# A two-layer graph network: own values transposed apart from the value product, the lone sort turn ahead of the last tiles, and loops that announce their closing branch

## The chip, the cores and the metric

The kernel runs on one core of a Trainium2 chip. The metric is the device time of one execution, from the first to the last instruction of the core with what lies around it, in microseconds.

## What is computed

Two layers of a graph network on 50000 nodes of 256 features and 75000 directed edges (25000 drawn, and one of each node to itself in addition):

```python
h = relu(layernorm(x))
h = batchnorm(h @ w1.T + b1) * gamma + beta
xw = (relu(h) @ w2.T + b2) @ w_gcn.T
x = x + segment_sum(xw[src] * dinv[src] * dinv[dst], dst) + b_gcn

h = relu(layernorm(x))
q, k, v = h @ Wq + bq, h @ Wk + bk, h @ Wv + bv      # 8 heads of 32, q scaled
s = sum(q[row] * k[col])                              # per edge and head
a = softmax of s over the edges of one row
x = x + segment_sum(a * v[col], row) @ Wo + bo
```

Batchnorm takes its mean and variance over all nodes, so the first layer is read in two passes.

## The kernel before

Nodes are worked in 98 tiles of 512, each as 128 partitions by 4 rows (`P`, `ROWS`, `TILE`); the 256 features are two halves (`KC`). The five engines run their own programs and meet at semaphores. There are four stages, each a `part` of its own.

**First stage** (146 to 676 us): layernorm and relu, transposes (`a_turn_ps`, L826), the product with w1 (`a_h_ps`, L835), ScalarE's evacuation (`h`, L783) and the store, while TensorE counts the edges by a histogram (L818).

**Second stage** (676 to 1245 us): batchnorm and relu (`hb`, L1067), one product with w2 and w_gcn multiplied out (`mix_ps`, L1098), VectorE's `mix` (L1173), ScalarE's `y_out` and `agg_out` (L1077, L1081) and their stores. Beside it the edges are sorted by their source with one-hots, prefix products and ranks, in takes of 16 columns. The tiles run in bodies of six; 13 bodies carry one take each (`body(b, True)`), three don't (`body(b, False)`), two tiles follow, and then one take runs alone (`for s in Fori(0, after)`, L1245 on VectorE). GpSimd writes every sorted column to memory with an indirect transfer (`put`, L1311); at the end SyncE loads the slots back (L1044), and VectorE makes the tables of the following stages from them (`absent` L1284, `slot_lane` L1289 to `sum_node` L1294).

**Projection stage** (1267 to 2448 us): the sums of gathered rows (`c_sum_ps`, L1685), x1 (`c_agg`, L1750), layernorm, transposes (L1673), and q, k, v as three f16 products of high and low parts (L1698).

**Attention stage** (2448 to 3607 us): per tile a softmax of the own edge and up to 8 further edges by node (`LAYERS`). A one-hot of the slots (`e_hot_h`, L2274) says which row of gathered values belongs to which node. TensorE turns it (L2212) and counts the prefix (L2216); it spreads q (L2240) and the scores (`e_layered`, product "seen", L2249), gets the attention of an edge (L2228), sums the values (`e_mean_ps`, L2200 with L2202, the own values, which ScalarE has scaled at L2175), and multiplies with Wo (`e_out_ps`, L2188, L2190). VectorE does `e_seen` (L2280) to `e_attention` (L2313), `e_counted` (L2319), `e_score`, `e_part_of` (L2336), `e_layered` (L2342) and the residual (`result`, L2266). GpSimd multiplies gathered values with their attention (L2122) and issues four gathers a tile (L2130). SyncE loads and stores.

What sets the order: `over_tiles` and `over_ring` unroll a software pipeline. `step` is called once per tile, `at(l)` is the tile l places back (or ahead, if negative), and the order of the `if at(...)` in `step` is that of the engine's queue. `over_ring` has six steps in a turn of its hardware loop (`RING`), `over_tiles` two, or four in the projection stage. `hold` and `wait_past` wait for a semaphore. Each engine runs its queue strictly in order.

## Time and profile before

| | us |
|---|---|
| median of 3 runs (lowest, highest) | 3610.21 (3609.66, 3615.55) |
| profiled execution, its own time | 3609.02 |
| its span | 3607.3 |
| busy in the span: TensorE / VectorE / ScalarE / GpSimd | 3174.1 / 2910.9 / 2664.3 / 1958.1 |
| preparation, first, second, projection, attention stage | 146, 530, 591, 1181, 1159 |

The busy times are of the whole span. The stages have different limits, so the rows below are of single stages. Where a row ends in brackets it names how long its engine stood idle before it, and which instruction ended the wait.

### The profile page before, as it was taken

To read this page: it belongs to the slowest core of one execution; us is meant where nothing else is said; L and a number is where in the kernel's file an instruction comes from. 1 tells how busy PE (TensorE), PEld (TensorE's weight loads), DVE (VectorE), ACT (ScalarE), POOL (GpSimd) and SP (SyncE) were. 2 spreads that over 40 slices of the span, in tenths; PEclk is the share of its full clock that TensorE was granted. 3 is DMA by queue.
4 is the path that set the end of the run, shared out by engine and by line. 5 is a ranking of instruction groups with operands and counts; after the bars stand their busy time and mean duration, and the time that the engine had idled before them with its cause. 6 is when DMAs were issued, how large, how long until landed. Compare 5 with 4: busy or idle time off the path is not lost. (4 is left out here: it accounts for less than half of the span.)

```text
span 3607.3 us, 83559 instructions
## 1 busy us (share of the span) xinstructions
PE 3174.1 (88%) x20978; PEld 2592.2 (72%) x20978; DVE 2910.9 (81%) x7964; ACT 2664.3 (74%) x7851; POOL 1958.1 (54%) x1649
## 2 busy tenths in 40 slices
PE   0399999699998359999999999965999999999998
PEld 0244444477776148888888888855999999999998
DVE  7788888677773448888888888866999999999996
ACT  0288888599999257777777777734888888888887
POOL 0244444055550367777777777725555555555552
PEclk6699999899999679999999999987999999999999
DMA  1255565488888268888888888846666666666663
GB/s 33 68 203 198 199 203 198 147 302 311 307 310 321 101 204 309 311 309 308 309 307 311 310 311 308 305 155 208 232 235 233 235 230 233 237 235 236 234 233 111
DMA packets 335120, 861.23 MB, mean 239 GB/s; under 512 B 97962, under 2 KB 152401, under 8 KB 322506
## 3 DMA queue, kind: packets, MB, share of 16 engines
q1 hardware_dynamic: 241082, 678.75, 52.9%
q0 software_dynamic: 65744, 78.93, 7.6%
q10 hardware_dynamic: 28224, 102.77, 7.0%
q8 instruction: 25, 0.41, 0.0%
q14 instruction: 45, 0.37, 0.0%
HBM read 521.95 MB, written 416.51 MB: 260 GB/s over the span
## 5 line engine op out<-in xcount | busy, mean ns | idle before, releaser
L2175 ACT ACTIVATE e_mine<-e_mine,e_attention 128x32 f32<-128x32 f32 x3136 | 684.8, 308 | 56.6 <-DVE e_attention L2313 56.2
L1698 PE MATMUL c_qkv_ps<-w_qkv_hi,c_ht_hi 128*128 128x256 f16 x2352 | 641.1, 273 | 0.0
L1698 PE MATMUL c_qkv_ps<-w_qkv_hi,c_ht_lo 128*128 128x256 f16 x2352 | 641.1, 273 | 0.0
L1698 PE MATMUL c_qkv_ps<-w_qkv_lo,c_ht_hi 128*128 128x256 f16 x2352 | 641.1, 273 | 0.0
L2130 POOL DMA_INDIRECT e_kv<-kv_table,e_near x392 | 420.9, 1074 | 127.9 <-issue 99.8
L1590 POOL DMA_INDIRECT c_got<-y_table,c_near x392 | 395.2, 1008 | 110.0 <-issue 93.9
L2122 POOL TENSOR_TENSOR e_kv<-e_kv,e_part_of 128x1024 f32<-128x1024 f32 x98 | 188.4, 1922 | 411.4 <-DVE e_part_of L2336 411.4
L2190 PE MATMUL e_out_ps<-w_out,e_mean_t 128*128 128x256 f32 x1568 | 392.8, 380 | 0.0
L835 PE MATMUL a_h_ps<-a_ht,w_t 128*128 128x512 f32 x784 | 361.8, 604 | 29.8 <-ACT h L783 29.5
L1098 PE MATMUL mix_ps<-w_mix,hb 128*128 128x256 f32 x1568 | 359.5, 383 | 26.9 <-ACT hb L1067 26.9
L765 POOL DMA_INDIRECT dst_slots<-dst_word,dst_goal x240 | 233.7, 974 | 268.0 <-ACT a_hn L801 196.3
L1098 PEld LDWEIGHTS mix_ps<-w_mix,hb 128*128 128x128 f32 x1568 | 297.3, 192 | 75.9 <-ACT hb L1067 33.8
L2200 PE MATMUL e_mean_ps<-e_hot,e_kv 128*128 128x128 f32 x1568 | 309.5, 279 | 4.7 <-issue 2.6
L2202 PE MATMUL e_mean_ps<-ident,e_mine 128*128 128x128 f32 x1568 | 303.9, 276 | 0.0
L2190 PEld LDWEIGHTS e_out_ps<-w_out,e_mean_t 128*128 128x128 f32 x1568 | 267.4, 191 | 44.4
L1583 POOL TENSOR_TENSOR c_x<-c_agg,c_x 128x1024 f32<-128x1024 f32 x98 | 231.2, 2359 | 123.8 <-ACT c_agg L1627 112.0
L1685 PE MATMUL c_sum_ps<-c_got,c_sum_hot 128*128 128x256 f32 x784 | 218.7, 403 | 74.5 <-DVE c_agg L1750 46.6
L835 PEld LDWEIGHTS a_h_ps<-a_ht,w_t 128*128 128x128 f32 x784 | 141.7, 191 | 192.7 <-issue 192.7
L1638 ACT ACTIVATE c_hn<-c_x,c_shift,c_rstd 128x256 f32<-128x256 f32 x392 | 203.4, 589 | 95.7 <-DVE c_shift L1773 95.7
L1311 POOL DMA_INDIRECT src_slots<-staged_word,staged_goal x224 | 224.1, 1000 | 91.4 <-issue 75.5
L1698 PEld LDWEIGHTS c_qkv_ps<-w_qkv_lo,c_ht_hi 128*128 128x128 f16 x2352 | 230.1, 98 | 36.6
L2200 PEld LDWEIGHTS e_mean_ps<-e_hot,e_kv 128*128 128x128 f32 x1568 | 246.2, 192 | 10.8 <-issue 3.7
(423 smaller groups left out, 8108.8 us busy)
## 6 DMA issues: line engine op xcount, KB each, us to landing
kv_table<-c_kv SPq DMA_DIRECT2D x98, 1024.0 KB, 6.7
h_table<-h ACTq DMA_DIRECT2D x98, 512.0 KB, 2.6
h<-h_table SPq DMA_DIRECT2D x98, 512.0 KB
y_table<-y_out ACTq DMA_DIRECT2D x98, 512.0 KB
agg_table<-agg_out SPq DMA_DIRECT2D x98, 512.0 KB
c_agg<-agg_table SPq DMA_DIRECT2D x98, 512.0 KB, 4.5
x_table<-c_x SPq DMA_DIRECT2D x98, 512.0 KB
q_table<-c_q SPq DMA_DIRECT2D x98, 512.0 KB, 4.2
```

What stands on the lines that cost most here:

```text
L765: nc.gpsimd.indirect_dma_start(out=dst_slots, out_offset=bass.IndirectOffsetOnAxis(ap=dst_goal[:, k:k + 1], axis=0), in_=dst_word[:, k:k + ...
L835: last = nc.tensor.matmul(h1_ps[:, oc * TILE:(oc + 1) * TILE], w1_t[:, kc, oc * P:(oc + 1) * P], ht[u][:, kc, :], start=kc == 0, stop=kc = ...
L1098: last = nc.tensor.matmul(mix_ps[u][:, j * D:(j + 1) * D], hb[u][:, kc, j * P:(j + 1) * P], w_mix[:, kc, :], start=kc == 0, stop=kc == KC - 1)
L1311: nc.gpsimd.indirect_dma_start(out=src_slots, out_offset=bass.IndirectOffsetOnAxis(ap=staged_goal[h][:, k:k + 1], axis=0), in_=staged_word ...
L1583: nc.gpsimd.tensor_tensor(x1[u][:, :, :], agg[w][:, :, :], xb[w][:, :, :], ALU.add).then_inc(x1_ready, 1)
L1590: nc.gpsimd.indirect_dma_start(out=got[w][:, j, :], out_offset=None, in_=y_table, in_offset=bass.IndirectOffsetOnAxis(ap=near[w][:, j:j + ...
L1698: last = nc.tensor.matmul(qkv_ps[n][:, j * D:(j + 1) * D], h[u][:, kc, j * P:(j + 1) * P], wt[:, kc, n * D:(n + 1) * D], start=m == 0, sto ...
L2130: nc.gpsimd.indirect_dma_start(out=kv[w][:, j, :], out_offset=None, in_=kv_table, in_offset=bass.IndirectOffsetOnAxis(ap=near[w][:, j:j + ...
L2175: last = nc.scalar.activation(of_head, of_head, ACT.Copy, scale=attention[u][:, j, h, 0:1])
L2190: last = nc.tensor.matmul(out_ps[:, j, :], mean_t[u][:, kc, row * P:(row + 1) * P], w_out[:, kc, :], start=False, stop=kc == KC - 1)
L2200: nc.tensor.matmul(mean_ps[kc][:, j * P:(j + 1) * P], kv[w][:, j, D + kc * P:D + (kc + 1) * P], hot[w][:, j, :], start=True, stop=False)
L2202: last = nc.tensor.matmul(mean_ps[kc][:, j * P:(j + 1) * P], mine[w][:, j, kc * P:(kc + 1) * P], ident[:, :], start=False, stop=True)
```

## The change

1. `over_tiles` and `over_ring` build their loops with `hint_back_edge=True`: one instruction at the top of each turn on each engine names the closing branch.
2. In the attention stage the node's own values no longer go through the value product's accumulation. `e_mean_ps` is one buffer for both halves; each half is four products, and then four transposes of the own values into the new `e_own_ps`. ScalarE copies `e_mean_ps`, and VectorE adds `e_own_ps` to the copy (`add_own`), twice per tile: one behind `e_attention`, one behind `e_layered`. TensorE's `mean` waits for one addition more.
3. The one-hot `e_hot_h` is made a tile ahead, in four pieces by `tensor_scalar` with a column of `slot_lane` (now f32), behind `e_attention`.
4. The first stage's pipeline gets one step deeper from the transposed copy on; GpSimd's puts there wait for one layernorm more.
5. In the second stage the take that runs alone goes ahead of the bodies without a take on TensorE and VectorE; GpSimd's puts of a take are a turn later, those of the last take wait for the outputs of tiles 87 to 94; VectorE's control values (`sort_both`) stand ahead of the last tiles.
6. In the projection stage the second `sums` stands behind `project(at(7), 2)`.

The diff, of which hunks that only shift a number of the pipeline are left out:

```diff
@@ -109,7 +109,7 @@
-with eng.Fori(head, last) as i:
+with eng.bass.Fori(head, last, engines=[eng.engine], hint_back_edge=True) as i:
...
@@ -248,7 +248,7 @@
-slot_lane = sb("slot_lane", [P, NT * ROWS], F16)
+slot_lane = sb("slot_lane", [P, NT * ROWS])
...
@@ -760,8 +760,11 @@
-if k % per_pair == 0 and k > 0:
-    pool.wait_ge(hn_ready[0], k // per_pair)
+pair, c = divmod(k, per_pair)
+if c == 0 and pair > 0:
+    pool.wait_ge(hn_ready[0], pair)
+if c == per_tile:
+    pool.wait_ge(hn_ready[1], pair + 1)
...
@@ -770,12 +773,12 @@
+if at(5) is not None:
+    i, u = at(5)
+    act.wait_ge(h1_ready[u], i + 1)
+    act.dma_start(h1_table[bass.ds((i * 2 + u) * P, P), :], h1[u][:, :, :].rearrange("p k c -> p (k c)")).then_inc(h1_stored[u], 16)
 if at(4) is not None:
     i, u = at(4)
-    act.wait_ge(h1_ready[u], i + 1)
-    act.dma_start(h1_table[bass.ds((i * 2 + u) * P, P), :], h1[u][:, :, :].rearrange("p k c -> p (k c)")).then_inc(h1_stored[u], 16)
-if at(3) is not None:
-    i, u = at(3)
...
@@ -826,8 +829,8 @@
-if at(2) is not None:
-    i, u = at(2)
+if at(3) is not None:
+    i, u = at(3)
...
@@ -851,7 +854,7 @@
-over_tiles(pe, plan, 2, step)
+over_tiles(pe, plan, 3, step)
...
@@ -1129,10 +1132,6 @@
-with pe.Fori(beside, plan.bodies) as b:
-    body(b, False)
-for t in range(plan.bodies * BODY, NT):
-    mix_tile(t // 2, t % 2)
...
@@ -1141,6 +1140,10 @@
+with pe.Fori(beside, plan.bodies) as b:
+    body(b, False)
+for t in range(plan.bodies * BODY, NT):
+    mix_tile(t // 2, t % 2)
...
@@ -1238,10 +1241,6 @@
-with dve.Fori(beside, plan.bodies) as b:
-    body(b, False)
-for t in range(plan.bodies * BODY - 1, NT):
-    mix_tile(t // 2, t % 2)
...
@@ -1256,18 +1255,20 @@
+with dve.Fori(beside, plan.bodies) as b:
+    body(b, False)
 dve.wait_ge(totals_ready, 2)
-v.tensor_copy(upto[:, :], prefix[0][:, 0:subtiles]).then_inc(tables, 1)
-done[0] += 1
 hold(dve, placed, takes * TAKEN + 1)
-dve.wait_ge(tables, done[0])
+v.tensor_copy(both[:, 1:2], dst_over[:, :])
+v.reduce_max(over[:, 1:2], degree[:, 0:subtiles], axis=AX.X)
+chain(v.tensor_copy(upto[:, :], prefix[0][:, 0:subtiles]))
 chain(v.tensor_tensor(upto[:, :], prefix[1][:, 0:subtiles], upto[:, :], ALU.add))
-v.reduce_max(over[:, 0:1], upto[:, :], axis=AX.X)
-chain(v.reduce_max(over[:, 1:2], degree[:, 0:subtiles], axis=AX.X))
+chain(v.reduce_max(over[:, 0:1], upto[:, :], axis=AX.X))
 v.tensor_scalar(over[:, 0:1], over[:, 0:1], float(P), None, ALU.is_gt)
 chain(v.tensor_scalar(over[:, 1:2], over[:, 1:2], float(LAYERS), None, ALU.is_gt))
-v.tensor_copy(both[:, 1:2], dst_over[:, :])
 v.tensor_tensor(both[:, 0:1], over[:, 0:1], over[:, 1:2], ALU.max).then_inc(over_ready, 1)
+for t in range(plan.bodies * BODY - 1, NT):
+    mix_tile(t // 2, t % 2)
...
@@ -1306,17 +1307,25 @@
-        if beside:
-            hold(pool, hot_ready_s, i * TAKEN + ((h + 1) * SLOTS + k + 1))
+        wait(i, h * SLOTS + k)
...
-put_by_src(0, 0, True)
+def a_turn_later(i, m):
+    hold(pool, hot_ready_s, i * TAKEN + (TAKEN + m + 1))
+def by_the_last_tiles(i, m):
+    turn, u = divmod(NT - TAKEN // 2 - 3 + m // 2, 2)
+    pool.wait_ge(y_ready[u], turn + 1)
 with pool.Fori(1, takes) as i:
-    put_by_src(i + -1, 1, True)
-    put_by_src(i, 0, True)
-put_by_src(takes + -1, 1, False)
+    for h in halves:
+        put_by_src(i + -1, h, a_turn_later)
+for h in halves:
+    put_by_src(takes + -1, h, by_the_last_tiles)
...
@@ -1710,10 +1719,10 @@
+if at(7) is not None:
+    project(at(7), 2)
 if at(3) is not None:
     sums(at(3), 1)
-if at(7) is not None:
-    project(at(7), 2)
...
@@ -2035,7 +2044,8 @@
-mean_ps = [part.enter_context(nc.psum_tensor(f"e_mean_ps{kc}", [P, TILE], F32)) for kc in range(KC)]
+mean_ps = part.enter_context(nc.psum_tensor("e_mean_ps", [P, TILE], F32))
+own_ps = part.enter_context(nc.psum_tensor("e_own_ps", [P, TILE], F32))
...
@@ -2164,7 +2175,7 @@
-nc.scalar.activation(mean_t[u][:, kc, :], mean_ps[kc][:, :], ACT.Copy).then_inc(mean_t_ready, 1)
+nc.scalar.activation(mean_t[u][:, kc, :], mean_ps[:, :], ACT.Copy).then_inc(mean_copied, 1)
...
@@ -2195,12 +2206,12 @@
-wait_past(pe, mean_t_ready, t * 2 + (kc - 1))
+wait_past(pe, mean_t_ready, t * 2 + kc)
 for j in range(ROWS):
-    nc.tensor.matmul(mean_ps[kc][:, j * P:(j + 1) * P], kv[w][:, j, D + kc * P:D + (kc + 1) * P], hot[w][:, j, :],
-                     start=True, stop=False)
-    last = nc.tensor.matmul(mean_ps[kc][:, j * P:(j + 1) * P], mine[w][:, j, kc * P:(kc + 1) * P],
-                            ident[:, :], start=False, stop=True)
+    nc.tensor.matmul(mean_ps[:, j * P:(j + 1) * P], kv[w][:, j, D + kc * P:D + (kc + 1) * P], hot[w][:, j, :],
+                     start=True, stop=True)
+for j in range(ROWS):
+    last = nc.tensor.transpose(own_ps[:, j * P:(j + 1) * P], mine[w][:, j, kc * P:(kc + 1) * P], ident[:, :])
...
@@ -2258,6 +2269,11 @@
+def add_own(at, kc):
+    t, u = ring_tile(at), at[1] % 2
+    dve.wait_ge(mean_copied, t * 2 + (kc + 1))
+    v.tensor_tensor(mean_t[u][:, kc, :], own_ps[:, :], mean_t[u][:, kc, :], ALU.add).then_inc(mean_t_ready, 1)
...
@@ -2266,14 +2282,6 @@
-if at(0) is not None:
-    t, s = ring_tile(at(0)), in_ring(at(0), SHORT)[0]
-    if not isinstance(t, int) or t >= SHORT:
-        hold(dve, hot_ready, t - (SHORT - 1))
-        hold(dve, prefix_ready, t - (SHORT - 1))
-    v.tensor_tensor(hot_h[s][:, :, :], lane[:, 0:P].unsqueeze(1).to_broadcast([P, ROWS, P]),
-                    slot_lane[:, bass.ds(t * ROWS, ROWS)].unsqueeze(2).to_broadcast([P, ROWS, P]),
-                    ALU.is_equal).then_inc(hot_h_ready, 1)
...
@@ -2312,6 +2320,16 @@
+if at(-1) is not None:
+    t, s = ring_tile(at(-1)), in_ring(at(-1), SHORT)[0]
+    if not isinstance(t, int) or t >= SHORT:
+        hold(dve, hot_ready, t - (SHORT - 1))
+        hold(dve, prefix_ready, t - (SHORT - 1))
+    for j in range(ROWS):
+        last = v.tensor_scalar(hot_h[s][:, j, :], lane[:, 0:P], slot_lane[:, bass.ds(t * ROWS + j, 1)], None, ALU.is_equal)
+    last.then_inc(hot_h_ready, 1)
+if at(3) is not None:
+    add_own(at(3), 0)
...
@@ -2341,10 +2359,12 @@
+    if at(3) is not None:
+        add_own(at(3), 1)
...
-over_ring(dve, NT, 0, 4, step)
+over_ring(dve, NT, 1, 4, step)
```

VectorE in the attention stage, one step before, from `e_layered` to the next `e_seen` (REGISTER_ALU and ISA are the queue's own instructions for waits; `e_x_4` is the residual):

```order
L2342 TENSOR_TENSOR e_layered<-e_score,e_layer 128x256
L2263 REGISTER_ALU
L2266 TENSOR_TENSOR e_x_4<-e_out_ps,e_x_4 128x512
L2274 ISA
L2274 TENSOR_TENSOR e_hot_h<-lane,slot_lane 128x512
L2280 ISA
L2280 TENSOR_TENSOR e_seen<-e_small_ps,absent 128x32x8
```

The same engine now, from `e_attention` to `e_counted`, and then the end of the step:

```order
L2321 TENSOR_TENSOR e_attention<-e_weight,e_inverse 128x288
L2329 ISA
L2329 TENSOR_SCALAR e_hot_h<-lane,slot_lane 128x128
...
L2274 REGISTER_ALU
L2275 TENSOR_TENSOR e_mean_t<-e_own_ps,e_mean_t 128x512
L2337 SCALAR_TENSOR_TENSOR e_counted,e_rank<-e_prefix_ps,e_hot_h 128x128 x4
...
L2360 TENSOR_TENSOR e_layered<-e_score,e_layer 128x256
L2274 REGISTER_ALU
L2275 TENSOR_TENSOR e_mean_t<-e_own_ps,e_mean_t 128x512
L2282 TENSOR_TENSOR e_x_3<-e_out_ps,e_x_3 128x512
```

The one-hot (four of its kind in a row) left the place between `e_layered` and `e_seen` and stands, with an addition, ahead of `e_counted`; an addition took its old place.

TensorE in the attention stage, the second half of the value product before (the pair stands four times):

```order
L2228 MATMUL e_small_ps<-e_attention,e_hot_t 128x64 x4
L2200 MATMUL e_mean_ps<-e_hot,e_kv 128x128
L2202 MATMUL e_mean_ps<-ident,e_mine 128x128
...
L2240 MATMUL e_q_ps<-e_q,e_hot_t 128x256 x4
L2249 MATMUL e_small_ps<-e_layered,e_hot 128x64 x4
```

and now:

```order
L2237 REGISTER_ALU
L2239 MATMUL e_small_ps<-e_attention,e_hot_t 128x64 x4
L1339 REGISTER_ALU
L2211 MATMUL e_mean_ps<-e_hot,e_kv 128x128 x4
L2214 MATMUL e_own_ps<-ident,e_mine 128x128 x4
```

The pairs are taken apart, and the own values' four go to a buffer of their own.

VectorE at the second stage's end before, from the loop without a take into the take that runs alone:

```order
L1173 TENSOR_TENSOR mix<-mix_ps,b_mix 128x1024
L1241 REGISTER_ALU
L1241 COMPARE_AND_BRANCH
L1173 TENSOR_TENSOR mix<-mix_ps,b_mix 128x1024 x3
L1245 UNCONDITIONAL_BRANCH
L1245 ISA
L1180 TENSOR_SCALAR sort_ints<-found 128x8
```

and now, from the take's last instruction to the last tiles:

```order
L1219 TENSOR_TENSOR src_goal<-sort_outside,sort_below 128x8
L1258 ISA
L1258 UNCONDITIONAL_BRANCH
...
L1258 COMPARE_AND_BRANCH
L298 ISA
L1262 COPY sort_both<-dst_over 128x1
...
L1269 TENSOR_TENSOR sort_both<-sort_over 128x1
L1176 TENSOR_TENSOR mix<-mix_ps,b_mix 128x1024 x3
L1273 TENSOR_SCALAR slow<-b_small 128x1
```

The take stands ahead of the loop without one (L1258), and the last three `mix` stand behind the control values.

## Rows read from the trace of the kernel before

In a timeline the columns are start (us), duration (us), engine, line, operation, output and inputs with shapes, the number of instructions, and in brackets the idle time before.

**Rows 1.** A stretch of the attention stage: PE, PEld, DVE, ACT, POOL busy; clock, DMA share, GB/s.

```profile
2600.00:3400.00 800.00, 800.00 (x5912) 742.66 (x5911) 727.13 (x1826) 675.48 (x2746) 438.83 (x354) 1.00 0.68 234
```

**Rows 2.** VectorE's timeline in one attention tile.

```profile
3011.17 0.42 DVE L2280 TENSOR_TENSOR e_seen<-e_small_ps,absent 128x256 f32<-128x256 f32 x1 [0.77 <-PE e_small_ps L2249]
...
3019.08 0.42 DVE L2342 TENSOR_TENSOR e_layered<-e_score,e_layer 128x256 f32<-128x256 f32 x1
3019.41 0.69 DVE L2266 TENSOR_TENSOR e_x<-e_out_ps,e_x 128x512 f32<-128x512 f32 x1
3020.01 1.80 DVE L2274 TENSOR_TENSOR e_hot_h<-lane,slot_lane 128x512 f16<-128x512 f16 x1
3022.40 0.42 DVE L2280 TENSOR_TENSOR e_seen<-e_small_ps,absent 128x256 f32<-128x256 f32 x1 [0.59 <-PE e_small_ps L2249]
```

**Rows 3.** The chain that ended last, in order of time.

```profile
2541.72 1.73 PE e_q_ps L2240 x8
2553.20 1.73 PE e_q_ps L2240 x8
...
2655.58 1.73 PE e_q_ps L2240 x8
```

**Rows 4.** TensorE's timeline in the projection stage.

```profile
1708.83 0.60 PE L1673 MATMUL c_turn_ps<-ident,c_hn 128*128 128x128 f32 x4
1709.27 0.27 PE L1698 MATMUL c_qkv_ps<-w_qkv_hi,c_ht_hi 128*128 128x256 f16 x1
...
1712.50 1.13 PE L1685 MATMUL c_sum_ps<-c_got,c_sum_hot 128*128 128x256 f32 x4 [0.45 <-DVE c_agg L1750]
```

**Rows 5.** ScalarE's timeline in the projection stage.

```profile
1710.80 2.08 ACT L1638 ACTIVATE c_hn<-c_x,c_shift,c_rstd 128x256 f32<-128x256 f32 x4 [0.97 <-DVE c_shift L1773]
```

**Rows 6.** TensorE's timeline in the same attention tile.

```profile
3009.77 1.00 PE L2249 MATMUL e_small_ps<-e_layered,e_hot 128*128 128x64 f32 x8
...
3013.00 0.38 PE L2200 MATMUL e_mean_ps<-e_hot,e_kv 128*128 128x128 f32 x2
3013.22 0.39 PE L2202 MATMUL e_mean_ps<-ident,e_mine 128*128 128x128 f32 x2
```

**Rows 7.** Line 2274 as a whole; shortest, median and longest in ns.

```profile
L2274 DVE TENSOR_TENSOR e_hot_h<-lane,slot_lane x98: 628/1801/2402, 2460.4 to 3554.2; 128x512 f16<-128x512 f16 x98
```

**Rows 8.** VectorE's timeline in the sort of the second stage.

```profile
690.45 0.24 DVE L1194 TENSOR_SCALAR sort_lane_hot<-lane,sort_fields 128x128 f16<-128x128 f16 x1
690.61 0.31 DVE L1193 TENSOR_SCALAR sort_hot<-lane,sort_subtile 128x392 f16<-128x392 f16 x1
```

**Rows 9.** GpSimd's timeline in the same attention tile.

```profile
3019.35 1.91 POOL L2122 TENSOR_TENSOR e_kv<-e_kv,e_part_of 128x1024 f32<-128x1024 f32 x1 [4.12 <-DVE e_part_of L2336]
```

**Rows 10.** VectorE's timeline at the second stage's end.

```profile
1190.85 1.23 DVE L1173 TENSOR_TENSOR mix<-mix_ps,b_mix 128x1024 f32<-128x1024 f32 x1 [1.97 <-ACT agg_out L1081]
...
1212.50 0.17 DVE L1216 TENSOR_TENSOR src_goal<-sort_outside,sort_below 128x8 f32 x1
...
1217.46 7.23 DVE L1284 TENSOR_SCALAR absent<-own_degree 128x392 bf16<-128x392 f32 x8
1240.07 0.57 DVE L1286 TENSOR_SCALAR slots_i<-slots 128x784 int32<-128x784 int32 x1 [15.38 <-DMA slots<-dst_slots]
...
1244.10 0.56 DVE L1294 SCALAR_TENSOR_TENSOR sum_node<-slots_vacant,slots_f 128x392 f32<-128x392 f32 x1
```

**Rows 11.** GpSimd's timeline at the second stage's end.

```profile
1218.06 6.75 POOL L1311 DMA_INDIRECT src_slots<-staged_word,staged_goal  x1 [0.30 <-issue]
```

**Rows 12.** ScalarE's timeline behind the last tile with a sort, and behind the last tile.

```profile
1097.42 1.69 ACT L1077 ACTIVATE y_out<-mix,dinv 128x256 f32<-128x256 f32 x4
...
1196.00 1.29 ACT L1081 ACTIVATE agg_out<-mix,own_scale 128x256 f32<-128x256 f32 x3
```

**Rows 13.** TensorE's timeline in the first stage: the first product, and one in the steady state.

```profile
157.05 5.72 PE L835 MATMUL a_h_ps<-a_ht,w_t 128*128 128x512 f32 x8
...
305.97 3.67 PE L835 MATMUL a_h_ps<-a_ht,w_t 128*128 128x512 f32 x8 [0.38 <-ACT h L783]
```

More of the change, by code:

```diff
@@ L138, in over_ring @@
     if last > head:
-        with eng.Fori(head, last) as i:
+        with eng.bass.Fori(head, last, engines=[eng.engine], hint_back_edge=True) as i:
             turn(i, False)
@@ L785, in step @@
                             last.then_inc(h1_ready[u], 1)
-                        if at(1) is not None:
-                            i, u = at(1)
+                        if at(2) is not None:
+                            i, u = at(2)
                             act.wait_ge(turned[u], i + 1)
@@ L803, in step @@
                             last.then_inc(hn_ready[u], 1)
-                    over_tiles(act, plan, 4, step)
+                    over_tiles(act, plan, 5, step)
                     for u in two:
@@ L882, in step @@
                                        std_ready[u], rstd_ready[u], shift_ready[u], i)
-                        if at(4) is not None:
-                            i, u = at(4)
+                        if at(5) is not None:
+                            i, u = at(5)
                             t2 = i * 2 + u
@@ L923, in _ @@
                     v.tensor_scalar(n_self[:, :], turn_ps[1][:, 0:NT * ROWS], uneven[:, 0:1], even[:, 0:1], ALU.mult, ALU.add).then_inc(all_taken, 1)
-                    over_tiles(dve, plan, 4, step)
+                    over_tiles(dve, plan, 5, step)
                     for u in two:
@@ L1298, in _, with put_by_src @@
                     beside, after, takes = load_takes(pool)
-                    def put_by_src(i, h, beside):
+                    def put_by_src(i, h, wait):
                         hold(pool, src_goals_ready, i * 2 + (h + 1))
@@ L2076, in build @@
             mean_t_ready = sem("e_mean_t_ready")
+            mean_copied = sem("e_mean_copied")
             product_ready = sem("e_product_ready")
```

## The prediction

> **What bounds the kernel now.** I read the busy shares of the attention stage first, then the timelines of single tiles, and at last the tail of the second stage. In the attention stage TensorE is busy for all of 800 us and VectorE for 727 [rows 1]. The reader is to see that "100% busy" says only that TensorE never waits: what a shorter TensorE is worth depends on which engine stands next. One attention tile lasts from one e_seen to the next, 3022.40 - 3011.17 = 11.23 us in this place [rows 2]; the chain of what ended last shows 11.38 as the usual tile ((2655.58 - 2553.20) / 9) [rows 3]. VectorE waits 0.59 us in the tile shown, for "seen", the last product [rows 2]. So its own work is 11.23 - 0.59 = 10.64 us: a close second. In the projection stage TensorE waits 0.45 us a tile for c_agg [rows 4], while ScalarE waits 0.97 us for VectorE's c_shift [rows 5]; VectorE in turn waits for ScalarE's rounded copy. That is a ring of VectorE and ScalarE, and TensorE follows it.
>
> **Attention: what TensorE saves.** A half of the value product is 16 passes: four values products and four products of the node's own values with the identity, two passes each. One kind stands 0.22 us from the next [rows 6], so 0.11 us a pass. The changed kernel keeps the 8 passes of values and puts 4 transposes for the other 8. Four f32 transposes take 1709.27 - 1708.83 = 0.44 us [rows 4]. Each half loses 0.44 us, a tile 0.88. TensorE alone would take 11.38 - 0.88 = 10.50 us.
>
> **Attention: what VectorE gets.** Two additions of 128x512 from PSUM and SBUF per tile. Their nearest row is the result's addition, of the same shape: it starts at 3019.41 and its successor at 3020.01, so 0.60 us each [rows 2], 1.20 in all. Out goes the one-hot of 128x512 in one piece, 1.80 us [rows 2, 7], and in come four of 128x128 with a column as the scalar. The sort has that form: it starts at 690.45 and what follows at 690.61, 0.16 us on [rows 8], so 0.64. Sum: 10.64 + 1.20 + 0.64 - 1.80 = 10.68 us.
>
> Why did the old one-hot take 1.80 when its shortest took 0.63 [rows 7]? GpSimd multiplies from 3019.35 to 3021.26 [rows 9]; the one-hot that began at 3020.01 ended at 3021.81, 0.55 us after GpSimd. It stood still while GpSimd had the memory. The new place is behind e_attention, when GpSimd issues gathers instead. For the new form the bounds are 0.64 and, if all four stand still behind one GpSimd instruction, the old 1.80. I take 0.64, the row of the same form. The Trainium skill, "SBUF — State Buffer", section "SBUF: two separate sides", says that a second pair of ports is an exclusive lock between VectorE and GpSimd, which tensor_tensor with two SBUF inputs contends for only with a reading GpSimd instruction, and tensor_scalar in its two-port modes with any. By that the new form may collide with a gather. A row here is like it: while "absent", a 16-bit tensor_scalar, ran for 7.23 us from 1217.46 [rows 10], a put of GpSimd took 6.75 us [rows 11] where the others take about 1. What such a collision costs VectorE is rival (e).
>
> **Attention: the ring that is left.** Not the sums of the engines decide, but this ring: VectorE's e_layered, then TensorE's "seen" of the same step, then VectorE's next e_seen. Before, e_layered ended 3019.08 + 0.42 - 3011.17 = 8.33 us into the step [rows 2], and TensorE came to "seen" only later. What is put ahead of e_layered now is 0.64 (one-hots) + 0.60 (first addition): it ends at 9.57. "Seen" started 3011.17 - 3009.77 = 1.40 us before e_seen [rows 2, 6]; with 0.06 us for the hand-over the step is 9.57 + 0.06 + 1.40 = 11.03 us. Behind e_layered VectorE has the second addition and a result left, 1.20 us in a gap of 1.46, so 0.26 us stay idle. TensorE's other chain binds less: the first addition is done at about 6.17, then the second half of the value product (12 passes, 1.32) and the query product (1.73, [rows 3]) end at 9.2. I add 0.05 us for brushes with GpSimd: 11.08 us, 0.30 less than 11.38. Times 95 of the 98 tiles (the rest are filling and emptying): **-28.5 us**. The bounds are 0 (a new wait takes all) and 0.69 a tile (VectorE never waits), -65.5 us.
>
> **Second stage: the last sort turn.** Before, the sort turn without a product beside it begins when the last mix ends, 1190.85 + 1.23 = 1192.08; its last instruction stands at 1212.50, the tables come later and the last is done at 1244.10 + 0.56 = 1244.66 [rows 10]. That tail is 52.6 us; in it VectorE waits 15.38 us for the slots, which wait for GpSimd's puts. Afterwards the turn runs 20 tiles earlier and its 16 puts go beside those tiles. The tail that is left: control values from the sum to "absent" 1.8 us and "absent" 7.2, 9.0 in all; beside them the slots, which can't be loaded before the last store is issued (ScalarE's last output ends at 1196.00 + 1.29 [rows 12], 5.2 us behind the last mix) and land 3.4 to 6.3 us later, 8.6 to 11.5; then the tables as before, 1244.66 - 1240.07 = 4.6. I take 11.1 + 4.6 = 15.7 (13.7 to 17.5), the late landing, as two stores of 512 KB go just ahead.
>
> The turn isn't free where it goes. TensorE and VectorE do nothing else for 1212.50 - 1192.08 = 20.4 us, and ScalarE, which bounds these tiles, has nothing in hand after its next input (its first output behind the boundary stands at 1097.42 [rows 12], right behind that input). Less some 1.2 us, since loads for which it waits there will have arrived, the pause costs 19.2 us. Sum: 15.7 + 19.2 - 52.6 = -17.7, taken as **-17.5 us** (-12 to -22). GpSimd's puts a turn later lie beside other work.
>
> **First stage.** In the steady state the cycle is product, ScalarE's evacuation, next product (the one at 305.97 waits 0.38 us for ScalarE's h [rows 13]); its length isn't touched by the depth. The first product, at 157.05 now [rows 13], starts behind the transposes of one more tile, half a cycle or so later: **+3 us** (0 to +5).
>
> **Projection stage.** The second half sums move behind the last third of the projection. TensorE's 0.45 us for c_agg [rows 4] goes, but the ring of VectorE and ScalarE [rows 5] keeps its length, and TensorE waits elsewhere: **0**, bounds 0 and -0.45 x 94 = -42 us.
>
> **Branch hints.** One instruction more per turn and engine. One start in six of the attention loop is 2553.20 - 2541.72 = 11.48 instead of 11.38 [rows 3], so a turn's branch costs 0.1 us, and the 15 turns 1.6 us. **0**, -1.6 at most.
>
> **The sum** against the profiled execution's 3609.0 us (the median of the runs is 1.2 above it): 3609.0 + 3 - 17.5 - 28.5 + 0 + 0 = **3566.0 us**. Against the median it would be 1.2 us more.
>
> **The rivals.** (a) The attention stage gains all that VectorE's sum allows: 10.69 us a tile, -65.5, 3528.5. For it: no wait of TensorE in the trace speaks for the ring. Against: the new e_seen reads what "seen" writes. (b) The new waits (ScalarE's copy, VectorE's addition, then the next half product in the same buffer) take it all: 11.38, 3594.5. For it: a hand-over between three engines twice a tile. Against: the slack of some 0.3 us in TensorE's other chain above. (c) The projection stage was TensorE's after all: 3566 - 42 = 3524. (d) The last sort turn frees nothing, the pause being as long as the tail saved: 3583.5. It is also the case of a change that doesn't do what it says there. (e) The slower side, one mechanism: the small one-hots on VectorE stand still behind GpSimd's gathers. They are ahead of e_layered, so the whole wait goes into the ring. With 1.80 us instead of 0.64 the step is 11.08 + 1.16 = 12.24, +0.86 x 95 = +82: 3609 + 3 - 17.5 + 82 = 3676. It makes the kernel slower from 0.45 us a tile on (43 us of gain over 95 tiles). For it: "absent" and the put [rows 10, 11]; against: the sort's 0.16 us [rows 8].
>
> **How the numbers follow.** Forecast 0.50; (a) 0.13; (b) 0.14; (c) 0.07; (d) 0.07; (e) 0.09. The range 3527 to 3598 holds the forecast, (a), (b) and (d), 0.84, and leaves out (c) and (e). About 0.2%, 7 us, is what a measurement can tell from no change. Faster: the forecast, (a), (c), (d) and half of (b), 0.84. Same: the half of (b) that meets a smaller gain in the second stage, 0.07. Slower: (e), 0.09.
>
> **What would show it.** In the changed profile: values products 0.22 us apart and transposes 0.11; e_seen starts 11.08 apart, with VectorE's idle before it near 0.3 and TensorE waiting ahead of "seen" for e_layered; e_hot_h in four pieces 0.16 apart; the projection's tile as before with TensorE's wait moved; the distance from the last mix to the last table near 16 us; ScalarE idle some 19 us once near the 78th tile of the second stage. The forecast is wrong if e_hot_h lasts 0.5 us and more a piece, or if VectorE idles ahead of its additions.

## The result, and the profile after

Eight executions of the changed kernel have a median of 3584.75 us (3580.40 to 3590.09), eight of the kernel before 3610.58 us. The ratio is 0.9926 with a 95% interval from 0.9915 to 0.9937: 26 us faster, inside the stated range of 3527 to 3598, and 19 us short of the forecast of 3566. The profiled execution took 3584.07 us with a span of 3582.2 us, 25.1 less than before.

The page after (busy us, share of the span, instructions), and the first line of its chain:

```profile
span 3582.2 us, 83256 instructions
PE 3133.2 (87%) x20194; PEld 2494.2 (70%) x20194; DVE 2940.5 (82%) x8454; ACT 2647.1 (74%) x7851; POOL 1928.8 (54%) x1649
DVE 24%; issue 6%; DVEq 1%; PE 1%; ACT 0%; DMA 0%; POOL 0%; POOLq 0%; ACTq 0%
```

The chain of what ended last was TensorE's before; now it is VectorE's, with 6% of the span in which an engine stood still for no reason that the profile shows ("issue"). The stretch of the attention stage that [rows 1] gives, after:

```profile
2600.00:3400.00 800.00, 788.78 (x5449) 685.47 (x5447) 753.98 (x2227) 684.41 (x2794) 425.78 (x359) 1.00 0.69 239
```

TensorE is no longer busy throughout (789 of 800 us) and VectorE rose from 727 to 754. The two bounds have met.

Stage by stage, from the starts of the last ScalarE evacuation of the first stage, the last table (`sum_node`), the last raw score (`c_raw`) and the end of the span:

| stretch | before | after | difference | predicted |
|---|---|---|---|---|
| start to the first stage's last `h` | 672.6 | 669.8 | -2.8 | +3 |
| to the last table | 571.5 | 552.4 | -19.1 | -17.5 |
| to the last raw score | 1156.9 | 1164.1 | +7.2 | 0 |
| to the end | 1206.3 | 1195.9 | -10.4 | -28.5 |

So two stages came near the forecast or better, and two lost 25 us against it.

**Attention.** VectorE's timeline of one tile, after, against [rows 2]:

```profile
3011.13 0.42 DVE L2288 TENSOR_TENSOR e_seen<-e_small_ps,absent 128x256 f32<-128x256 f32 x1 [0.21 <-PE e_small_ps L2260]
...
3014.97 0.32 DVE L2315 TENSOR_SCALAR e_total<-e_total 128x32 f32<-128x32 f32 x1
3015.32 0.35 DVE L2317 RECIPROCAL e_inverse<-e_total 128x32 f32<-128x32 f32 x1
3015.80 0.46 DVE L2321 TENSOR_TENSOR e_attention<-e_weight,e_inverse 128x288 f32<-128x288 f32 x1
3016.19 0.74 DVE L2329 TENSOR_SCALAR e_hot_h<-lane,slot_lane 128x128 f16<-128x128 f16 x4
3016.84 0.69 DVE L2275 TENSOR_TENSOR e_mean_t<-e_own_ps,e_mean_t 128x512 f32<-128x512 f32 x1
...
3020.43 0.41 DVE L2360 TENSOR_TENSOR e_layered<-e_score,e_layer 128x256 f32<-128x256 f32 x1
3020.76 0.68 DVE L2275 TENSOR_TENSOR e_mean_t<-e_own_ps,e_mean_t 128x512 f32<-128x512 f32 x1
3021.36 0.68 DVE L2282 TENSOR_TENSOR e_x<-e_out_ps,e_x 128x512 f32<-128x512 f32 x1
3022.25 0.42 DVE L2288 TENSOR_TENSOR e_seen<-e_small_ps,absent 128x256 f32<-128x256 f32 x1 [0.21 <-PE e_small_ps L2260]
```

and TensorE's, against [rows 6]:

```profile
3013.11 1.05 PE L2211 MATMUL e_mean_ps<-e_hot,e_kv 128*128 128x128 f32 x8
3014.00 0.60 PE L2214 MATMUL e_own_ps<-ident,e_mine 128*128 128x128 f32 x4
3014.47 0.27 PE L2199 MATMUL e_out_ps<-b_out,all_b 128*128 128x256 bf16 x1
...
3017.59 1.16 PE L2211 MATMUL e_mean_ps<-e_hot,e_kv 128*128 128x128 f32 x8 [0.16 <-DVE e_mean_t L2275]
...
3020.90 1.10 PE L2260 MATMUL e_small_ps<-e_layered,e_hot 128*128 128x64 f32 x8
```

The reader is to see the ring that was forecast: e_layered ends at 3020.84, "seen" starts 0.06 us later, at 3020.90, and e_seen 1.35 us after that. The tile is 3022.25 - 3011.13 = 11.12 us (11.08 forecast), VectorE idles 0.21 (0.26 forecast), the four one-hots take 0.65 (0.64), an addition 0.61 (0.60), the half value product 3014.47 - 3013.11 = 1.36 (1.32). e_layered ends 9.71 us into the step where 9.57 was forecast; 0.12 of these 0.14 us are in `e_total` at 3014.97, which takes 0.32 us where the one in the tile read before took 0.20.

But the other tiles of a turn of six are longer. Six e_seen starts stand 2698.91 - 2631.95 = 66.96 us apart, 11.16 a tile. And behind the last turn of the loop the starts stand 13.86 and 12.48 us apart. ScalarE shows where it begins, in the one row there with a long idle time that no other engine ended:

```profile
3466.22 3.29 ACT L2186 ACTIVATE e_mine<-e_mine,e_attention 128x32 f32<-128x32 f32 x15 [3.40 <-issue]
```

**Projection.** In the steady loop the tiles are to 0.01 us what they were: 87 raw scores (`c_raw`) keep their distance of 20.8 to 20.9 us from those before. The wait of TensorE moved, as forecast, from the sums ([rows 4]) to the transposes:

```profile
1519.59 0.66 PE L1682 MATMUL c_turn_ps<-ident,c_hn 128*128 128x128 f32 x4 [0.45 <-DVE c_ht_lo L1751]
```

Then, at the loop's exit, one step took 15.32 us instead of 10.90 and the next 12.26 instead of 10.89. TensorE, between two pairs of transposes:

```profile
2284.37 0.38 PE L1682 MATMUL c_turn_ps<-ident,c_hn 128*128 128x128 f32 x2
2291.01 0.69 PE L1682 MATMUL c_turn_ps<-ident,c_hn 128*128 128x128 f32 x2 [6.25 <-issue]
```

6.25 us of "issue": the profile shows nothing for which TensorE waited. From the first to the last raw score the stage takes 6.2 us more than before; these are 6.2 of the 7.2 us that it lost.

**Second stage.** ScalarE in the pause for the sort turn, and VectorE's tail, against [rows 10]:

```profile
1098.94 1.29 ACT L1084 ACTIVATE agg_out<-mix,own_scale 128x256 f32<-128x256 f32 x3
1118.91 1.52 ACT L1070 ACTIVATE hb<-h,bn_shift,bn_scale 128x512 f32<-128x512 f32 x2 [18.68 <-PE mix_ps L1101]
```

```profile
1207.93 1.23 DVE L1176 TENSOR_TENSOR mix<-mix_ps,b_mix 128x1024 f32<-128x1024 f32 x1 [1.96 <-ACT agg_out L1084]
...
1210.72 7.11 DVE L1285 TENSOR_SCALAR absent<-own_degree 128x392 bf16<-128x392 f32 x8
1218.19 0.57 DVE L1287 TENSOR_SCALAR slots_i<-slots 128x784 int32<-128x784 int32 x1 [0.35 <-DMA slots<-dst_slots]
...
1222.22 0.56 DVE L1295 SCALAR_TENSOR_TENSOR sum_node<-slots_vacant,slots_f 128x392 f32<-128x392 f32 x1
```

ScalarE idles 18.68 us (19.2 forecast); the tail from the last mix's end to the last table's is 1222.78 - 1209.16 = 13.6 us (15.7 forecast), since the slots had landed when `absent` was done but for 0.35 us.

**First stage.** The first product, the steady state, and what it waits for, against [rows 13]:

```profile
160.99 5.28 PE L838 MATMUL a_h_ps<-a_ht,w_t 128*128 128x512 f32 x8
```

```profile
406.45 3.67 PE L838 MATMUL a_h_ps<-a_ht,w_t 128*128 128x512 f32 x8 [0.38 <-ACT h L786]
...
411.57 3.67 PE L838 MATMUL a_h_ps<-a_ht,w_t 128*128 128x512 f32 x8
```

The first product is 3.9 us later (3 forecast). But every second product now follows the transposes without a wait: the evacuations stand 5.26 and 5.12 us apart by turns, where both were 5.26. That is 0.07 us a tile, 6.9 in all, where nothing was forecast.

### The profile page after: what moved, and what is told of

It reads as the page before. It is cut to its first block and busy times, and to the rows that moved or that the text cites. A ratio compares the mean times of both kernels' runs of the same rounds, so it can differ in the third digit from the quotient of the medians.

```text
span 3582.2 us, 83256 instructions
## 1 busy us (share of the span) xinstructions
PE 3133.2 (87%) x20194; PEld 2494.2 (70%) x20194; DVE 2940.5 (82%) x8454; ACT 2647.1 (74%) x7851; POOL 1928.8 (54%) x1649
## 5 line engine op out<-in xcount | busy, mean ns | idle before, releaser
L2141 POOL DMA_INDIRECT e_kv<-kv_table,e_near x392 | 395.7, 1009 | 128.3 <-issue 99.7
L1584 POOL TENSOR_TENSOR c_qk<-c_q,c_kv 128x1024 f32<-128x1024 f32 x98 | 232.7, 2374 | 37.6 <-DVE c_kv L1744 35.5
L1744 DVE SCALAR_TENSOR_TENSOR c_kv<-c_qkv_ps,unscale,b_qkv 128x1024 f32<-128x1024 f32 x196 | 249.5, 1274 | 3.1 <-PE c_qkv_ps L1707 3.1
L1707 PEld LDWEIGHTS c_qkv_ps<-w_qkv_hi,c_ht_lo 128*128 128x128 f16 x2352 | 230.5, 98 | 27.1
L1707 PEld LDWEIGHTS c_qkv_ps<-w_qkv_hi,c_ht_hi 128*128 128x128 f16 x2352 | 230.6, 98 | 24.9
```

What stands on the lines that cost most here:

```text
L1584: nc.gpsimd.tensor_tensor(qk[u][:, :, :], qb[w][:, :, :], kv[w][:, :, 0, :], ALU.mult).then_inc(qk_ready, 1)
L1707: last = nc.tensor.matmul(qkv_ps[n][:, j * D:(j + 1) * D], h[u][:, kc, j * P:(j + 1) * P], wt[:, kc, n * D:(n + 1) * D], start=m == 0, sto ...
L1744: v.scalar_tensor_tensor(goes, qkv_ps[n][:, :].rearrange("p (j d) -> p j d", j=ROWS), unscale[:, 0:1], b_qkv[:, n * D:(n + 1) * D].unsquee ...
L2141: nc.gpsimd.indirect_dma_start(out=kv[w][:, j, :], out_offset=None, in_=kv_table, in_offset=bass.IndirectOffsetOnAxis(ap=near[w][:, j:j + ...
```

## The experiments

All are ratios to runs of the kernel before in the same series. For the attention stage the table has two numbers from each trace: the time of a turn of six tiles in its steady loop (the mean of 12 turns), and the time from the first to the last e_seen.

| kernel | median us | ratio (95%) | turn of six | first to last e_seen |
|---|---|---|---|---|
| before | 3610.6 | 1 | 68.25 | 1101.1 |
| changed | 3584.75 | 0.9926 (0.9915, 0.9937) | 66.93 | 1088.5 |
| e1_no_hints | 3592.26 | 0.9954 (0.9938, 0.9971) | 68.62 | 1103.4 |
| e2_hints_alone | 3619.53 | 1.0029 (1.0017, 1.0040) | 68.26 | 1106.1 |
| e3_hints_two_tile | 3583.49 | 0.9925 (0.9909, 0.9942) | 68.34 | 1100.9 |
| e4_layered_first | 3554.62 | 0.9848 (0.9832, 0.9865) | 65.19 | 1061.1 |
| e5_one_hot_undone | 3606.71 | 0.9991 (0.9982, 1.0001) | 68.42 | 1109.0 |
| e6_own_undone | 3600.43 | 0.9975 (0.9966, 0.9985) | 68.25 | 1105.8 |
| e7_best | 3547.41 | 0.9828 (0.9811, 0.9844) | 65.20 | 1061.4 |
| e8_three_undone | 3601.00 | 0.9977 (0.9967, 0.9986) | 66.91 | 1085.4 |
| e9_hint_vector | 3545.16 | 0.9818 (0.9802, 0.9834) | 65.19 | 1054.7 |
| e10_not_scalar | 3543.59 | 0.9815 (0.9799, 0.9831) | 65.20 | 1054.5 |
| e11_one_hots_late | 3650.21 | 1.0109 (1.0092, 1.0126) | 71.67 | 1160.4 |

**The announcement, three runs.** All of it off (e1), alone on the kernel before (e2), and on the changed kernel only in the loops of two tiles a turn (e3):

```diff
# e1_no_hints, in over_tiles and over_ring
-with eng.bass.Fori(head, last, engines=[eng.engine], hint_back_edge=True) as i:
+with eng.Fori(head, last) as i:
# e3_hints_two_tile, in over_tiles (over_ring as in e1)
+with eng.bass.Fori(head, last, engines=[eng.engine], hint_back_edge=slots == 2) as i:
```

> The changed kernel with both loop helpers back to plain loops, all else kept. Theory 1 (an announced back edge is free inside the loop but dear at its exit): in the changed kernel the projection tile behind the loop came 15.3 instead of 10.9 us after its forerunner, in the attention stage 13.9 and 12.5 instead of 11.2 and 11.4. Without the announcement these go, -6.2 us in the projection stage and -3.5 to -5 in the attention stage, and the attention loop pays 0.1 us a turn again (+1.6). The first stage tells a second thing: its tile fell from 5.26 to 5.26 and 5.12 by turns; if that is the announcement's (one back edge per two tiles), it goes back to 5.26, +6.9 us; if it is the deeper pipeline's, it stays. So -7 to -10 us (3575 to 3578) if it is the depth, about -1 to -3 (3582 to 3584) if it is the announcement. Theory 2 (the announcement is free everywhere, the losses at the exits come from the longer straight code of the changed kernel): the exits stay as slow, the total within 2 us.

> The kernel before with the announcement alone. Theory 1 (free inside, dear at the exit): the projection stage longer by 6 us at its exit, the attention stage by 3 to 5 and shorter by 1.6 inside; with the first stage's gain of 6.9 if that is the announcement's: 3610.6 + 6 + 4 - 1.6 - 6.9 = 3612, without it 3619. Theory 2 (no cost at exits): 3602 to 3610.

> The changed kernel with the announcement only in the loops of two tiles a turn (first and second stage), plain loops in the projection and attention stages. Theory 1: -6.2 us in the projection stage, -3.5 to -5 at the attention loop's exit, +1.6 inside it, the first stage unchanged: 3584.8 - 9 = 3575 to 3577. Theory 2: the same as the changed kernel within 2 us.

Theory 1 was right on the exits and wrong on the loop. The exits: the time from the first to the last raw score of the projection stage is 1054.9 us in e1 and 1060.6 in the changed kernel; alone on the kernel before the announcement makes 1060.0 of 1054.4. So it costs 5.6 to 5.7 us there. But e1 is not faster than the changed kernel, it is 7.5 us slower. VectorE in e1, at a turn's end in the attention stage:

```profile
2566.36 0.68 DVE L2282 TENSOR_TENSOR e_x<-e_out_ps,e_x 128x512 f32<-128x512 f32 x1
2568.65 0.42 DVE L2288 TENSOR_TENSOR e_seen<-e_small_ps,absent 128x256 f32<-128x256 f32 x1 [1.62 <-issue]
```

It waited for no other engine. In its steady loop the turn takes 68.62 us in e1 and 68.34 in e3 instead of 66.93; the attention loop's code is the same in both, so their difference is one of executions. The loop has 15 turns and 14 back edges (the traces show 14 such stops), so 1.4 to 1.7 us each are 20 to 24 us. Plain code at the exit gives back 7.5: the last eight distances between e_seen starts add up to 94.3 us in the changed kernel and to 86.8 in e1 and e3. Without the announcement the changed kernel's attention stage isn't faster than the one before (1103.4 and 1100.9 against 1101.1 us).

Why did the plain loop of the kernel before not cost this? VectorE's waits between 2600 and 3400 us, before and in e1 (in total, times, longest):

```profile
DVE e_seen L2280 <- PE e_small_ps L2249: 46.3, 71, 0.8
```

```profile
DVE e_seen L2288 <- issue: 19.2, 12, 1.8
```

VectorE never stood still for more than 0.8 us there, always for TensorE: no stop of 1.6 us was hidden in it. The DMA queues of the same 800 us tell the difference (packets, MB, share), before and in e1:

```profile
q1 hardware_dynamic: 78112, 150.26, 53.7%
q0 software_dynamic: 22405, 37.00, 14.5%
```

```profile
q1 hardware_dynamic: 77267, 149.08, 52.8%
q0 software_dynamic: 22379, 36.96, 14.3%
q14 instruction: 58, 0.48, 0.2%
```

The plain attention loop of the kernel before moved no instructions at all; that of the changed kernel moves five packets a turn (58 in e1, 59 in e3), and with the announcement none. So the announcement does away with transfers that the changed kernel itself brought in. VectorE's turn grew from 156 to 186 busy instructions (1826 and 2227 in 800 us); whether the length or the place of the code in memory brings the transfers, no run separates. In e2 the announcement bought nothing inside the loop (68.26 us a turn, 68.25 without), since there was nothing to buy; it costs 5 us at the exit.

The first stage's second finding is decided too: without the announcement its evacuations run from 164.4 to 667.9, 503.5 us, as in the changed kernel (503.5), so its gain is the depth's. In e3 the gain at the exits and the loss in the turns cancelled, and the expected -9 didn't come.

The Trainium skill, "Runtime: NRT & Kernel Launch", section "Instruction fetch mechanics", says that a taken branch whose target is outside the two pages held forces a fetch before execution goes on. The 1.62 us of VectorE in e1, with five instruction packets a turn, agree with that. The stops behind the announced loops may be like it, seen from the other side: there the code that isn't looped to has to be fetched. That reading of the exit is argued from where the idle time stands, not shown: one instruction packet falls into TensorE's stop (2288 to 2290 us), but in e1 one comes at the same place, and nothing stops. That the announcement brings the stop is shown (e1, e3).

**The order in the ring.**

```diff
@@ e4_layered_first, VectorE's step
-v.reduce_sum(part_of[s]...).then_inc(part_ready, 1)      # ahead of e_layered
 v.tensor_tensor(layered[u]...).then_inc(layered_ready, 1)
+v.reduce_sum(part_of[s]...).then_inc(part_ready, 1)
```

> The changed kernel with VectorE's e_part_of (0.34 us) put behind e_layered instead of ahead of it. It tests the ring e_layered, seen, e_seen, which was read from the changed kernel's tile: e_layered ends 9.7 us into the step, e_seen starts 1.4 us later, VectorE idles 0.21 us. Ring theory: e_layered comes 0.34 us earlier, the ring is 10.8 us, VectorE's own sum of 10.9 us becomes the bound, so the tile falls from 11.16 by 0.2 us (VectorE's idle before e_seen near 0), 90 tiles: -15 to -19 us, 3566 to 3570. Rival (VectorE's own sum is the bound already and the 0.21 us is the unavoidable hand-over): within 3 us of the changed kernel. Slower if GpSimd's product, which starts 0.34 us later, meets the other instructions worse.

The ring theory holds. The median fell by 30 us, more than the 15 to 19 expected: the turn is 65.19 instead of 66.93 us, 0.29 a tile, and VectorE idles noticeably ahead of e_seen only at one of six tiles (0.22 us, and no longer for TensorE). The first and last e_seen, in the changed kernel and in e4:

```profile
L2288 DVE TENSOR_TENSOR e_seen<-e_small_ps,absent x98: 412/424/425, 2463.1 to 3551.6; 128x256 f32<-128x256 f32 x98
L2288 DVE TENSOR_TENSOR e_seen<-e_small_ps,absent x98: 411/424/426, 2468.4 to 3529.5; 128x256 f32<-128x256 f32 x98
```

VectorE's own sum is the bound then, 65.19 / 6 = 10.87 us a tile, as expected (10.9). TensorE is close behind: it is busy for 793 of the 800 us from 2600 on, which leaves it 0.09 us a tile.

**Its two parts, each undone.**

```diff
# e5_one_hot_undone: the one-hot of before, at the step's head
-for j in range(ROWS):
-    last = v.tensor_scalar(hot_h[s][:, j, :], lane[:, 0:P], slot_lane[:, bass.ds(t * ROWS + j, 1)], None, ALU.is_equal)
+v.tensor_tensor(hot_h[s][:, :, :], lane[...].to_broadcast([P, ROWS, P]), slot_lane[...].to_broadcast([P, ROWS, P]), ALU.is_equal)
# e6_own_undone: pairs in one buffer, no add_own, mean_t_ready from ScalarE's copy
```

> The changed kernel with the one-hot of the attention stage back as one tensor_tensor at the step's head (f16 column), the own values still apart. VectorE's sum by the rows: 10.64 + 1.20 = 11.84 us a tile and no gap left, against 11.16 now: +0.68 to 0.75 us x 95 = +65 to 71 us, 3649 to 3656, slower than the kernel before. If instead GpSimd's product makes the old one-hot shorter in its new surroundings (0.63 us alone), the tile is 11.1 and the time that of the changed kernel.

> The changed kernel with the own values back in the value product (no additions), the new one-hots kept. Theory: TensorE is the bound again at 11.36 to 11.38 us a tile with VectorE idle about 1.9 us; the back edge is announced, so no 11.49 among them: +0.21 us x 95 = +20 us to the changed kernel, 3603 to 3606. Rival (the four small one-hots ahead of e_layered are what holds the changed kernel at 11.16): the tile would stay below 11.2.

e6 is as expected in the tile (11.375 us, VectorE idle 1.5 to 1.8), and about 3 us lower in all. e5 is not: the tile is 11.40 us, not 11.84. The old one-hot in it, and GpSimd beside it:

```profile
3000.68 0.98 DVE L2290 TENSOR_TENSOR e_hot_h<-lane,slot_lane 128x512 f16<-128x512 f16 x1
3001.58 0.41 DVE L2296 TENSOR_TENSOR e_seen<-e_small_ps,absent 128x256 f32<-128x256 f32 x1
```

```profile
2999.20 1.91 POOL L2133 TENSOR_TENSOR e_kv<-e_kv,e_part_of 128x1024 f32<-128x1024 f32 x1 [4.13 <-DVE e_part_of L2354]
```

It is 0.98 us long here and ended at 3001.66, 0.55 us after GpSimd's product (3001.11), exactly as in the kernel before, where it was 1.80 long [rows 2, 9]. Its end is set by GpSimd; how long it "takes" is only how early VectorE comes to it. This holds for all 70 one-hots between 2600 and 3400 us in both kernels (0.54 to 0.55 us behind the product). Of the 1.80 us of the kernel before at least 0.82 were spare time, and the part undone cost 22 us, not 65.

**The first three stages undone.**

```diff
# e8_three_undone: first stage's depth, second stage's sort turn, order of the half sums as before
```

> The changed kernel with parts 4 to 6 undone (first stage's depth, second stage's sort turn, order of the half sums); announcement and attention stage as changed. The stages follow one another, so each is read by itself. Expected from the two traces: the first stage back to 5.26 us a tile at both parities and 3 us longer in all; the second stage's last mix some 17 us earlier but the tail 52 us again, +19 us; the projection stage at 11.12 and 11.18 as it is. Sum +22 us: 3605 to 3608. If instead the attention stage's start or the clock carried part of the gain: less than 3600.

Stages are read by themselves. First stage: 161.5 to 671.4, 509.9 us for 97 tiles, 5.26 each. Second: last `h` to last table 568.7 us against 552.4, so the sort turn's move is worth 16 us. Over all traces this stretch is 567.6 to 571.5 us in the three kernels with the old order (before, e2, e8) and 551.0 to 554.7 in the ten with the new one, again 16 us between the means. Projection: first to last raw score 1060.7 us against 1060.6, so the moved half sums are worth nothing. The total of 3601.0 is 16 us above the changed kernel and 4 below what was expected, 3 of which are in the attention stage (1085.4 us).

**A better version, and where the exit costs.** e7 has the order of e4, plain loops in `over_tiles`, the announcement in `over_ring`; e9 and e10 keep it there for VectorE alone, and for all but ScalarE.

```diff
# over_ring: e9_hint_vector, then e10_not_scalar
+with eng.bass.Fori(head, last, engines=[eng.engine], hint_back_edge=(lead, lag) == (1, 4)) as i:
+with eng.bass.Fori(head, last, engines=[eng.engine], hint_back_edge=(lead, lag) != (3, 3)) as i:
```

> The changed kernel with e_part_of behind e_layered, and the announcement kept only in the attention stage's six-tile loop. From the runs so far: 3554.6 for the first alone; plain loops give back 5.7 us at the projection loop's exit and 1.9 us at the first stage's start: 3547. If the announcement in the first stage or the projection stage did something useful elsewhere: 3552 or more.

> e7_best with the announcement on VectorE's attention loop alone. In the trace of e7_best ScalarE stands 3.1 us without a reason behind its loop (issue), and TensorE and VectorE wait for it; in e1_no_hints the only idle time at a turn's end that nothing explains is VectorE's 1.6 us. Theory: a back edge costs where the engine has no slack (VectorE alone), the exit costs where it is announced and the engine is next to bound (ScalarE). So the turns stay at 65.2 us and the exit loses 3 to 5 us less: 3543 to 3545. Rival (the exit's loss is VectorE's): 3547.

> e7_best with the announcement on all engines' attention loops but ScalarE's. By the same theory the same 3543 to 3545; if TensorE's or GpSimd's back edge matters in the turns, this one is faster than e9_hint_vector.

e7 came out as forecast, 3547.4 us. In e9 and e10 the turn is the same as in e7, and at the loop's exit the starts stay 10.7 to 10.8 us apart where e7 has 13.5 and 12.3: the stretch of e_seen is 6.7 and 6.9 us shorter than in e7. From the last raw score to the end it is less, 4.0 and 5.7 us, as the first e_seen comes 2.7 and 2.8 us later behind the last raw score (75.8 and 75.9 us against 73.1; the other traces have 74.7 to 79.7). The medians are 2.3 and 3.8 us lower; the intervals of the ratios overlap, so only the traces tell e9 and e10 from e7. The back edge costs in VectorE's queue, since the announcement on VectorE alone keeps the turn at 65.19 us (e9); the exit costs in ScalarE's, since the loss goes when ScalarE's loop alone is plain (e10). e10 beats both kernels: 0.9815, 67 us under the kernel before.

**The price of the last rival.**

```diff
# e11_one_hots_late: the four small one-hots behind VectorE's second addition
```

> e7_best with the four small one-hots behind VectorE's second addition, in the midst of GpSimd's 1.9 us product. It prices the rival that small one-hots stand still behind a GpSimd instruction. If they stand still, they end about 0.55 us after GpSimd's product or later: 1 us longer a tile, 10.87 to 11.8, 95 tiles: +85 us, 3630. If they don't, the tile stays at 10.87 and the time at 3547.

```profile
3012.39 1.76 DVE L2364 TENSOR_SCALAR e_hot_h<-lane,slot_lane 128x128 f16<-128x128 f16 x4
```

```profile
3011.71 1.91 POOL L2133 TENSOR_TENSOR e_kv<-e_kv,e_part_of 128x1024 f32<-128x1024 f32 x1 [5.02 <-DVE e_part_of L2355]
```

Four one-hots last 1.76 us instead of 0.74 and end at 3014.15, 0.53 us after GpSimd's product. The first of them carries the wait: the other three take some 0.16 us each behind it. The tile is 71.67 / 6 = 11.94 us, 1.08 above e7 where 0.93 was expected, and the kernel is 1.1% slower than the one before, 103 us above e7 (85 expected). The rival's price was sized well (1.16 us) and its mechanism exists, but against GpSimd's product. Beside the gathers, where the change put them, the one-hots take 0.65 us.

## Why the prediction was right, and where it wasn't

The sign and the range held. The 43 us forecast were 26, and what was missing isn't one mechanism but several terms.

1. **Branch hints, "0, -1.6 at most": wrong in both directions.** I took one start of 11.48 us instead of 11.38 as the price of a branch. It was none: the next start gives it back (11.49 and then 11.23 us, turn after turn), and the turn is the same with the announcement (e2). The step that failed is to carry that price over to the changed kernel. There a plain back edge of VectorE costs 1.4 to 1.7 us (e1, e3), with instruction transfers in every turn that the loop before did not have. The announcement is worth 20 to 24 us in the turns of the attention stage, and costs 7.5 at its exit and 5.7 at the projection stage's (e1, e3). I had no term for an exit.
2. **Projection stage, 0.** Right in the steady loop to the hundredth (e8), +6 by the exit, which is point 1.
3. **Attention, -28.5.** The ring was right (e4) and the tile read within 0.04 us. Of the 18 us missing to the measured -10.4, about 8 are the other tiles (66.93 / 6 = 11.155 us, 0.22 gained a tile, not 0.30), 8 the exit and the emptying, where the starts stand 13.86, 12.48, 12.44 and 11.59 us apart, and 2 lie ahead of the first and behind the last e_seen.
4. **First stage, +3.** The filling was sized well (3.9). "Its length isn't touched by the depth" failed: a product no longer waits for ScalarE every second tile, and 97 tiles gain 6.9 us (e1, e8). I had the wait of 0.38 us in front of me and took it for the evacuation's alone.
5. **Second stage, -17.5.** -19.1 measured, with some luck: over all traces the move is worth 16 (see e8). The tail is 13.6 instead of 15.7, the slots having landed early; its terms (8.6 to 11.5, and 4.6) allow 13.2 to 16.1, not the 13.7 to 17.5 that I wrote. The pause shows as 18.7 us of idle ScalarE (19.2), but from the last `h` to the last mix the stage is on average 23 us longer than with the old order (517 to 540), so moving the turn costs some 4 us more than this idle time; where they lie was not looked into.

A smaller error hid behind a right number. "Its own work is 10.64 us" counted the one-hot's 1.80 as work. I had written that the one-hot stood still for GpSimd, and did not take that second off. The sum for the changed kernel was untouched by that, since the row went out whole; for e5, which puts it back, it led me 45 us astray. VectorE's sum itself, 10.68 us, measured 10.87 (e4).

Of the rivals, (a), (c) and (d) did not happen; (a) sums to 3529.0, not 3528.5. (b), that new waits take all, did not either, yet without the announcement the attention stage would have gained nothing (e1, e3), by another mechanism. (e) stands as a mechanism at another place (e11).

## What to carry to other kernels

An edit that adds instructions to a hardware loop can change what its back edge costs, so the price read in the old loop doesn't carry over: look whether instructions are transferred inside the new one, and whether its engine stops at the turn's end. Read a duration that always ends a fixed time behind another engine's instruction as an end, not as a length. And in a ring of three engines look for what stands in the ring without belonging there: 0.34 us of e_part_of moved behind e_layered were worth more than the whole change.

## What the runs showed of the hardware

- In the changed kernel a plain back edge in VectorE's queue cost 1.4 to 1.7 us a turn of 186 busy instructions, with five instruction packets transferred a turn (e1, e3); in the kernel before, with 156 a turn, a plain loop transferred none and its turn took as long as with the announcement (68.25 and 68.26 us). Announced on VectorE alone, no stop and no packet were left (e9).
- An announced loop costs at its exit, in the first instructions behind it: 6.25 us of idle TensorE in the projection stage, 3.4 us of idle ScalarE in the attention stage; of the stages' time 5.6 to 5.7 us in the first and 4 to 7.5 us in the second (e1, e2, e3, e9, e10).
- VectorE's 16-bit one-hots, in one piece as tensor_tensor or in four as tensor_scalar, ended 0.53 to 0.55 us after GpSimd's product in the three kernels read in which the two met (before, e5, e11); beside its gathers four of them took 0.65 us.
